# A graph layer with a mixture of experts: the down projection of 152-row blocks by features, the up projection of 128-row blocks by tokens

### What is the reference?

```python
def _moe_forward(x, router_w, w1, w2, shared_gate_up, shared_down, shared_gate_w):   # x: 625 tokens, D = F = 1024, E = 8, K = 2
    probs = jax.nn.softmax(xf @ router_w, axis=-1)
    topw, topi = jax.lax.top_k(probs, K)
    combine = jnp.zeros((n, E)).at[jnp.arange(n)[:, None], topi].add(topw)
    h = jax.nn.silu(jnp.einsum('nd,edf->nef', xf, w1))      # up projection of each expert
    ye = jnp.einsum('nef,efd->ned', h, w2)                  # down projection of each expert
    routed = jnp.einsum('ne,ned->nd', combine, ye)
    gu = xf @ shared_gate_up
    gate, up = (gu[:, :F], gu[:, F:])
    shared = jax.nn.silu(gate) * up @ shared_down
    shared = jax.nn.sigmoid(xf @ shared_gate_w) * shared
    return routed + shared
```

### What does the change do?

For the blocks of 128 rows the up projection goes by tokens (`hu`, 24 matmuls of 512 columns for each half), silu is taken straight from PSUM into `he_t`, and eight transposes (`ht`) turn the result into the layout that the down projection reads. For the blocks of 152 rows the down projection goes by features (`yf`, four units of 32 matmuls); ScalarE copies one half of a unit out of PSUM, VectorE adds the other half to it, and sixteen transposes (`rows_back`) turn it back into rows before the store. The blocks of 208 and 224 rows keep both forms. `he_hi` and `he_lo` become halves of one tile, so that one matmul can stream both. Not shown: counters of semaphores, the buffers `he_t` and `y_f`, and code that only moved into functions (`out_rows`, `hidden_features`).

```diff
...
+    ONE = [len(rows) == 1 for rows in ROWS_OF]
+    TURNED = [len(rows) == 2 and sum(rows) <= 160 for rows in ROWS_OF]
+    assert not TURNED[FIXED]
+    he_units = lambda q: [("hu", q, h) for h in range(2)] if ONE[q] else [("he", q, n) for n in range(KF // 2)]
+
+    def between(q, following):
+
+        if ONE[q]:
+            return [("ht", q, 0)] + following[:2] + [("ht", q, 1)] + following[2:] + y_units(q)
+        if TURNED[q]:
+            yf, y = [("yf", q, n) for n in range(KF // 2)], y_units(q)
+            return following[:2] + yf[:3] + y[:2] + yf[3:] + following[2:] + y[2:]
+        return following[:2] + y_units(q)[:1] + following[2:] + y_units(q)[1:]
+
...
-        units += he_units(q) + xe_units(q + 1)[:2] + y_units(q)[:1] + xe_units(q + 1)[2:] + y_units(q)[1:]
+        units += he_units(q) + between(q, xe_units(q + 1))
...
@@ block.scalar @@
+            def hidden_tokens(q):
+
+                job, rows = J_X + 4 * q, ROWS_OF[q][0]
+                for h in range(2):
+                    key = ("hu", q, h)
+                    split_hi(job + h + 1)
+                    wait_unit(key)
+                    nc.scalar.activation(he_t[0:rows, h, :], PS(key)[0:rows, 0, :], ACT.Silu).then_inc(silu_done, 1)
+                    act.wait_ge(silu_done, silus[q] + h + 1)
+                    act.sem_inc(free[slot(key)], 1)
+
+            def hidden_across(q, h):
+
+                key, rows = ("ht", q, h), ROWS_OF[q][0]
+                hi_of(key, he_hi[:, h * HK:(h + 1) * HK, 0:rows], PB(key)[:, 0:HK * rows].rearrange("p (k t) -> p k t", t=rows))
+
...
+            def features_out(q, n):
+
+                key, width = ("yf", q, n), sum(ROWS_OF[q])
+                wait_unit(key)
+                copy(y_feat(q, n), PS(key)[:, :, width:2 * width]).then_inc(yf_copied, 1)
+
+            def turned_out(q):
+
+                job = J_X + 4 * q
+                split_hi(job + 3)
+                features_out(q, 0)
+                features_out(q, 1)
+                split_hi(job + 4)
+                features_out(q, 2)
+                out_rows(q, 0, 0)
+                out_rows(q, 0, 1)
+                features_out(q, 3)
+                for key in xe_units(q + 1)[2:]:
+                    rows_hi(key)
+                out_rows(q, 1, 0)
+                out_rows(q, 1, 1)
+
...
@@ block.vector @@
+            def features_out(q, n):
+
+                key, width = ("yf", q, n), sum(ROWS_OF[q])
+                dve.wait_ge(yf_copied, turns[q] + n + 1)
+                V_.tensor_tensor(y_feat(q, n), PS(key)[:, :, 0:width], y_feat(q, n), ALU.add).then_inc(yf_added, 1)
+                V_.drain().then_inc(free[slot(key)], 1)
+
+            def turned_out(q):
+
+                job = J_X + 4 * q
+                split_lo(job + 3)
+                features_out(q, 0)
+                features_out(q, 1)
+                split_lo(job + 4)
+                features_out(q, 2)
+                features_out(q, 3)
+                for key in xe_units(q + 1)[2:]:
+                    rows_lo(key)
+
+            def expert(q, j=None):
+
+                job = J_X + 4 * q
+                if ONE[q]:
+                    split_lo(job + 1)
+                    split_lo(job + 2)
+                    hidden_across(q, 0)
+                else:
+                    hidden_features(q, j)
                 for key in xe_units(q + 1)[:2]:
                     rows_lo(key, j)
-                split_lo(job + 3, j)
+                if TURNED[q]:
+                    turned_out(q)
+                    return
+                if ONE[q]:
+                    hidden_across(q, 1)
+                else:
+                    split_lo(job + 3, j)
                 for key in xe_units(q + 1)[2:]:
                     rows_lo(key, j)
+                if ONE[q]:
+                    split_lo(job + 3)
                 split_lo(job + 4, j)
 
...
@@ block.tensor @@
+            def hidden_tokens(q):
+
+                job, rows = J_X + 4 * q, ROWS_OF[q][0]
+                for h in range(2):
+                    key = ("hu", q, h)
+                    claim(key)
+                    by_tokens(key, PS(key)[0:rows, 0, :], (xe_hi, xe_lo), job + h, slice(0, rows),
+                              comes=lambda k: weights_in(job + h, k)).then_inc(ready[slot(key)], 1)
+
+            def hidden_across(q, h):
+
+                rows = ROWS_OF[q][0]
+                pe.wait_ge(silu_done, silus[q] + h + 1)
+                transposes(("ht", q, h), lambda a: he_t[0:rows, h, a * 128:(a + 1) * 128], HK, rows, rows)
+
+            def hidden_features(q, j=None):
 
                 job, width = J_X + 4 * q, sum(ROWS_OF[q])
-                pe.wait_ge(lo_out, by(rows_in[q], j, BR))
                 for h in range(2):
                     wh, wl = w_hi[(job + h) % 2], w_lo[(job + h) % 2]
                     for n in range(h * HK // 2, (h + 1) * HK // 2):
@@ -2289,18 +2430,77 @@
                                            stop=k == KF - 1)
                         last.then_inc(ready[slot(key)], 1)
 
+            def arrivals(q, j):
+
+                if ONE[q]:
+                    return lambda k: nth[("ht", q, k // HK)] if k % HK == 0 else None
+                return lambda k: by(nth[("he", q, k // 2)], j, BR) if k % 2 == 0 and k >= KF // 2 else None
+
+            def features_out(q, n):
+
+                key, width, job = ("yf", q, n), sum(ROWS_OF[q]), J_X + 4 * q + 2 + n // 2
+                wh, wl = w_hi[job % 2], w_lo[job % 2]
+                claim(key)
+                for a in range(2):
+                    w_cols = slice((2 * n + a) % HK * 128, ((2 * n + a) % HK + 1) * 128)
+                    for k in range(KF):
+                        if a == 0 and n == 0 and arrivals(q, None)(k) is not None:
+                            pe.wait_ge(lo_out, arrivals(q, None)(k))
+                        if a == 0 and n % 2 == 0:
+                            weights_in(job, k)
+                        mat(PS(key)[:, a, 0:2 * width], wh[:, k, w_cols], he[:, :, k, 0:width], start=k == 0, stop=False)
+                        last = mat(PS(key)[:, a, 0:width], wl[:, k, w_cols], he_hi[:, k, 0:width], start=False, stop=k == KF - 1)
+                last.then_inc(ready[slot(key)], 1)
+
+            def rows_back(q, h):
+
+                pe.wait_ge(yf_added, turns[q] + 2 * h + 2)
+                for s, rows in enumerate(ROWS_OF[q]):
+                    key = ("y", q, h, s)
+                    claim(key)
+                    for a in range(HK):
+                        last = nc.tensor.transpose(PB(key)[0:rows, a * 128:(a + 1) * 128],
+                                                   y_feat(q, 2 * h + a // 2)[:, a % 2, s * 128:s * 128 + rows], ident[:, :])
+                    last.then_inc(ready[slot(key)], 1)
+
+            def turned_out(q):
+
+                features_out(q, 0)
+                features_out(q, 1)
+                features_out(q, 2)
+                rows_back(q, 0)
+                features_out(q, 3)
+                for key in xe_units(q + 1)[2:]:
+                    rows_across(key)
+                rows_back(q, 1)
+
+            def expert(q, j=None):
+
+                job = J_X + 4 * q
+                pe.wait_ge(lo_out, by(rows_in[q], j, BR))
+                if ONE[q]:
+                    hidden_tokens(q)
+                    hidden_across(q, 0)
+                else:
+                    hidden_features(q, j)
                 pe.wait_ge(xg_loaded, by(gathered[q + 1], j, 16 * BC))
                 for key in xe_units(q + 1)[:2]:
                     rows_across(key, j)
+                if TURNED[q]:
+                    turned_out(q)
+                    return
+                if ONE[q]:
+                    hidden_across(q, 1)
+                    for key in xe_units(q + 1)[2:]:
+                        rows_across(key)
                 for h in range(2):
                     for s, rows in enumerate(ROWS_OF[q]):
                         key = ("y", q, h, s)
                         claim(key, j)
                         by_tokens(key, PS(key)[0:rows, 0, :], HE, job + 2 + h, slice(s * 128, s * 128 + rows),
-                                  arrives=(lambda k: by(nth[("he", q, k // 2)], j, BR) if k % 2 == 0 and k >= KF // 2 else None)
-                                  if h == s == 0 else None,
+                                  arrives=arrivals(q, j) if h == s == 0 else None,
                                   comes=(lambda k: weights_in(job + 2 + h, k, j)) if s == 0 else None).then_inc(ready[slot(key)], 1)
-                        if h == s == 0:
+                        if h == s == 0 and not ONE[q]:
                             for later in xe_units(q + 1)[2:]:
                                 rows_across(later, j)
 ```

More of the change, by code:

```diff
@@ L160, in gps_layer @@
     y_units = lambda q: [("y", q, h, s) for h in range(2) for s in range(len(ROWS_OF[q]))]
-    he_units = lambda q: [("he", q, n) for n in range(KF // 2)]
+    ONE = [len(rows) == 1 for rows in ROWS_OF]
```

(71 more changed lines are left out.)

### What did one profiled run look like?

One profiled execution on the slowest core, in us unless ns is written; L12 is line 12 of the kernel. 1 busy time (PEld: TensorE's weight loads), 2 busy tenths in 40 slices (PEclk: granted clock), 3 DMA queues, 4 the chain that ended last, 5 costly groups with the idle time before them and its releaser, 6 DMA issues.

```text
span 1063.5 us, 16078 instructions
## 1 busy us (share of the span) xinstructions
PE 1047.4 (98%) x6128; PEld 904.0 (85%) x6128; DVE 635.0 (60%) x962; ACT 472.6 (44%) x771; POOL 78.5 (7%) x123
## 2 busy tenths in 40 slices
PE   7999999999999999999999999999999999999998
PEld 5889998887788999978888999989789887877877
DVE  6789967766565765432366352345487486557546
ACT  4413354538787413220232422224577476556540
POOL 5000010000000000000000054000100010000004
PEclk9999999999999999999999999999999999999999
DMA  9722112123312122541200634243767878677617
GB/s 354 297 80 80 41 41 80 40 79 128 119 51 71 49 79 80 186 129 39 79 1 4 220 114 112 80 178 118 263 239 279 286 275 299 234 264 245 235 41 294
DMA packets 76694, 156.44 MB, mean 147 GB/s; under 512 B 8489, under 2 KB 8987, under 8 KB 76618
## 3 DMA queue, kind: packets, MB, share of 16 engines
q1 hardware_dynamic: 65656, 127.30, 34.6%
q0 software_dynamic: 6416, 20.00, 5.3%
q10 hardware_dynamic: 4546, 8.10, 2.1%
HBM read 133.89 MB, written 21.49 MB: 146 GB/s over the span
## 4 chain that ended last, share of the span: by engine, by line
PE 82%; DVE 7%; ACT 4%; DVEq 2%; DMA 2%; issue 1%; POOL 1%; POOLq 0%; ACTq 0%; SPq 0%
PE ps L1855 21%; PE ps L1856 21%; PE ps L1857 21%; PE ps L2287 7%; DVE w_lo L1106 3%; PE ps L2288 3%; PE ps L1954 1%; PE ps L2186 1%; PE ps L2187 1%; PE ps L2117 1%; PE ps L2118 1%; PE ps L1968 1%; PE ps L1901 1%; ACT src_oh L885 1%; DMA y_second<-expert_rows,slots 1%
## 5 line engine op out<-in xcount | busy, mean ns | idle before, releaser
L2287 PE MATMUL ps<-xe,w_hi 128*128 128x304 f32 (+3 forms) x512 | 137.4, 350 | 1.6 <-DVE w_lo L1106 1.6
L2288 PE MATMUL ps<-xe,w_lo 128*128 128x152 f32 (+3 forms) x512 | 123.1, 240 | 0.0
L1112 DVE TENSOR_TENSOR w_lo<-w_raw,w_hi 128x2048 fp32r<-128x2048 f32 x41 | 93.1, 2289 | 38.5 <-ACT w_hi L771 36.3
L2287 PEld LDWEIGHTS ps<-xe,w_hi 128*128 128x128 f32 x512 | 96.1, 188 | 4.8 <-DVE w_lo L1106 2.7
L1855 PE MATMUL ps<-w_hi,xt_hi 128*128 128x512 f32 (+1 forms) x240 | 96.0, 400 | 3.6 <-DVEq L1422 2.0
L2288 PEld LDWEIGHTS ps<-xe,w_lo 128*128 128x128 f32 x512 | 97.7, 191 | 0.3
L1106 DVE TENSOR_TENSOR w_lo<-w_raw,w_hi 128x1024 fp32r<-128x1024 f32 x68 | 78.8, 1221 | 31.7 <-ACT w_hi L767 31.3
L771 ACT CAST w_hi<-w_raw 128x2048 fp32r<-128x2048 f32 x41 | 77.2, 1909 | 45.1 <-PE ps L2187 36.2
L1106 DVE TENSOR_TENSOR w_lo<-w_late,w_hi 128x1024 fp32r<-128x1024 f32 x64 | 74.1, 1220 | 36.3 <-ACT w_hi L767 34.9
L1857 PE MATMUL ps<-w_hi,xt_lo 128*128 128x512 f32 (+1 forms) x240 | 93.6, 390 | 0.0
L1856 PE MATMUL ps<-w_lo,xt_hi 128*128 128x512 f32 (+1 forms) x240 | 93.6, 390 | 0.0
(11 more groups left out here) (354 smaller groups left out, 2212.7 us busy)
## 6 DMA issues: line engine op xcount, KB each, us to landing
w_raw<-in_L_ffn_w SPq DMA_DIRECT2D x64, 512.0 KB, 5.5
w_late<-in_L_ffn_w SPq DMA_DIRECT2D x64, 512.0 KB, 3.8
w_raw<-in_L_gnn_W_neigh SPq DMA_DIRECT2D x8, 1024.0 KB, 6.7
w_raw<-in_L_gnn_W_self SPq DMA_DIRECT2D x8, 1024.0 KB, 5.0
w_raw<-in_L_ffn_shared_gate_up SPq DMA_DIRECT2D x8, 1024.0 KB, 6.1
expert_rows<-ctx_s POOLq DMA_DIRECT2D x15, 512.0 KB, 13.3
w_raw<-in_L_mix_Wv SPq DMA_DIRECT2D x4, 1024.0 KB, 13.2
w_raw<-in_L_mix_Wk SPq DMA_DIRECT2D x4, 1024.0 KB, 5.0
```

Source lines behind the costliest of these rows:

```text
L1112: V_.tensor_tensor(w_lo[b][:, k, :], w_raw[s][:, :, :], as32(w_hi[b][:, k, :]), ALU.subtract).then_inc(lo_done, 1)
L2287: mat(PS(key)[:, a, 0:2 * width], wh[:, k, w_cols], xe[:, :, k, 0:width], start=k == 0, stop=False)
L2288: last = mat(PS(key)[:, a, 0:width], wl[:, k, w_cols], xe_hi[:, k, 0:width], start=False, stop=k == KF - 1)
```

### What were the times without the change?

| | |
|---|---|
| time, median of 3 executions | 1065.79 us (1065.7 to 1067.96) |
| the profiled execution's own time | 1065.63 us |
| its span in the trace | 1063.5 us |
| TensorE matmuls, busy | 1047.4 us, 98% of the span |
| VectorE, ScalarE, busy | 635.0 us (60%), 472.6 us (44%) |
| chain that ended last: TensorE, VectorE, ScalarE | 82%, 7%, 4% |
| granted TensorE clock | 1.00 in every stretch asked for |

### What was predicted before the run?

TensorE was taken to bound the routed blocks; 8 us off three 152-row blocks and 3.6 us off two 128-row blocks, together 11.7 us of 1065.8, gave 1054 us, between 1047 and 1061 us.

### What happened to the run time?

The kernel needs nearly the same time, 0.38% less.

The changed kernel takes 1062.22 us (median of six executions, 1060.74 to 1062.96), against 1066.12 us for the kernel before on the same chip. The ratio is 0.9962, with a 95% interval from 0.9952 to 0.9972: 3.9 us faster, where 12 us were forecast.

A forecast was written before the change was run, and what follows sets the result against it.

The forecast's parts named there:

- The work that goes: Down projection of 152-row blocks: 4.7 us less a block; up projection of 128-row blocks: 2.8 us less, before new waits.
- the sum: The prediction's count over three 152-row blocks (8 us) and two 128-row blocks (3.6 us): together 11.7 us less.
- The single prices: TensorE: 0.235 us a 512-column matmul by tokens, a pair by features 0.23 to 0.26 us, a transpose 0.09 us.
- the list of new waits: New TensorE waits: about 1.2 and 0.8 us in a 152-row block, about 1 us in a 128-row block.
- The wait for the last of the hidden state: 152-row down projection: first new unit needs the hidden state's last rows at its seventh pair, a wait of 1.2 us.
- The wait before the last transposes: End of a 152-row block: last transposes need the copy and sum behind the last unit, about 0.8 us.
- the waits of the 128-row blocks: Down projection waits until ScalarE and VectorE have emptied three turned buffers, about 1 us a block.
- The split between the blocks: Gain of 8 us for three 152-row blocks and 3.6 us for two 128-row blocks.
- The strongest way to the other side: 128-row blocks: loads and splits can't keep up, four or five TensorE waits of 3 us bring 1068 us.

### Why was the prediction wrong?

It said 1054 us, between 1047 and 1061, and the kernel took 1062.2, against 1066.1 before: faster, as forecast, but by 3.9 us instead of 12.

**The work that goes was sized about right.** The prediction took 2.8 us off each 128-row block and 4.7 us off each 152-row block (96 matmuls by tokens for 64 pairs by features and 16 transposes). With the waits of TensorE taken out, the two 128-row blocks got 2.3 and 2.7 us shorter. In the three 152-row blocks the part behind the up projection got 4.3, 4.0 and 3.6 us shorter, read in the kernel with separate buffers told of below, where the clock stayed at 1.00 in them: 2.2 us less in all than the sum has. The single prices held: 11.1 us for an up projection by tokens, 0.25 to 0.26 us a pair, 0.1 us a transpose. TensorE's busy time fell by 12.3 us with the full change, where the sum took 19.7 us off; it fell by 15.4 us with the separate buffers, where fewer matmuls ran at half the clock.

**The step that failed is the list of new waits.** It had two for a 152-row block, 1.2 us for the last of the hidden state and 0.8 us before the last transposes, and 1.0 us for a 128-row block. It left out that ScalarE has to wait for the store of the first half before it can copy the second half into the same buffer. Before the change, the copies of the two halves of a 152-row block's first output tile started 10.7 us apart (932.44 and 943.11 us in the second block), and the store of the first was over when the second came. The new order brings them 6.1 us apart where nothing holds them up, while the store kept the buffer for 5.8 to 7.1 us. In the trace ScalarE waits for it at the end of five blocks of 128 and 152 rows, 10.6 us in all, with the split of the next weights behind it in its order. The hidden state then comes late, and TensorE idles. Half of ScalarE's wait, 5.3 us, lies in the 128-row blocks, and there the order is not the reason: the copies stood 5.8 and 6.2 us apart before and would stand 5.6 us apart now. There the store kept its buffer longer, 7.1 and 6.9 us where it had been at most 5.1 and 5.5; what lengthened it was not isolated.

**The main cause of the missing 8 us is this wait for the store.** With a buffer of its own for the second half the changed kernel took 1055.1 us instead of 1062.2, and 0.9893 of the kernel before, which is inside the forecast. The same buffer in the kernel before changed nothing (1066.3 us, ratio 1.000). About half of the 7.1 us is idle time of TensorE, 3.6 us by the trace. That the kernel with separate buffers comes so near to 1054 us is partly luck: TensorE no longer waits for the low parts of the weights behind each 128-row block (the next up projection takes 19.2 us for 20.8, and 16.1 for 17.2), a gain of 2.7 us that the sum did not have, against the 2.2 us by which it took too much work off.

**The other half is, as an estimate, the clock, which the prediction didn't have at all.** It took every matmul at the pace of before, whose granted clock was 1.00. With separate buffers the mean granted clock of an execution rose by about 0.004, or 4 us. With the full change the clock fell to 0.50 behind the waits of two of the three 152-row blocks, and a pair took 0.47 us instead of 0.25. With about 7 us of matmuls added that fill the idle time, the clock stayed at 1.00 in these blocks and the kernel became 2.4 us faster (1059.8 us). The Trainium skill, "TensorE: Matmul & The Clock Gate", "HAM oscillation — how this bites in real kernels", describes waits of 3 to 5 us between bursts of matmuls that bring the clock down again and again. The trace agrees that idle time between bursts is followed by 0.50, but its gaps were shorter, 1.54, 0.20 and 1.13 us, and the measurement decides.

**The wait for the last of the hidden state was real, and about as large as forecast.** With the store out of the way 1.0 to 1.3 us are left of it in each 152-row block, where 1.2 were forecast. The wait before the last transposes is 0.4 us, half of the 0.8 forecast, and the waits of the 128-row blocks add up to 1.1 and 1.3 us, for 1.0.

**The split between the blocks was off.** The prediction gave 8 us to the 152-row blocks and 3.6 to the 128-row ones. The 152-row part alone brought 1.6 us (ratio 0.9985), the 128-row part alone 2.6 us (0.9975). The second had its routed blocks end 4.0 us earlier, with the 2.7 us behind the 128-row blocks in it that the sum did not have, and its last stage took 2.2 us longer while VectorE waited 3.1 us more for a gather. That loss was not explored.

**The strongest way to the other side did not come.** The prediction feared late loads and splits at every job of a 128-row block. Both 128-row blocks got shorter, the second from 28.1 to 26.4 us. But it had seen that one wait of ScalarE holds up what stands behind it, and there the real cost came in, from a store and not from a load.

### What carries over to other kernels?

When a change shortens or regroups a stage, list every buffer that is filled more than once in it, and compare the new distance of two fills with the time that its reader takes, a store to memory included; here 10.7 us had shrunk to 6.1 in the 152-row blocks, and the store took up to 7.1. Don't take the reader's time from the kernel before as fixed: in the 128-row blocks it grew from at most 5.5 us to 7.1. An engine with a fixed order passes such a wait on to whatever stands behind it, so look at what comes next in that order. And where TensorE is the bound, price a new idle string twice: once as time, and once for the matmuls behind it that may run at half the clock.

### What did the runs show of the hardware?

- The granted clock fell to 0.50 although no single wait was longer than 1.54 us: 1.54, 0.20 and 1.13 us, with short runs of matmuls in between, were followed by about 6 us in which pairs took 0.47 us. The middle 152-row block had waits of 0.35, 0.20 and 1.13 us, and its clock stayed at 1.00.
- Filling an idle stretch with matmuls that nobody reads made a kernel faster: about 7 us of added work, 2.4 us less time.
- A store of 256 KB from ScalarE's queue, issued at 936.32 us, kept its buffer until 943.3 us, 7.0 us, while the DMA engines moved 314 GB/s in all. The Trainium skill, "DMA: Bandwidth & Descriptors", "Anatomy of one DMA — SWDGE (gpsimd) path", fits 2.0 us and the bytes at 436 GB/s for one transfer of the other kind of queue; as an estimate that would be 2.6 us here. The trace has more than twice as much, and the measurement decides.
- The executions of one kernel differ with their mean granted clock: with the full change 1060.74 us at 0.997 and 1062.95 at 0.994.
